# A causal depthwise convolution, on VectorE as tap products or on TensorE inside the input projection

**Trace summary.** How to read it: one execution, slowest core, us unless ns; L and a number is a source line. 1 busy time by engine, 2 the same in 40 slices (tenths; PEclk the granted TensorE clock), 3 DMA queues, 4 the chain that set the end, 5 groups by cost and what they waited for, 6 DMA issues and landing times.

```text
span 442.8 us, 3817 instructions; the slowest of 8 cores (437.2 to 442.8 us)
## 1 busy us (share of the span) xinstructions
PE 333.4 (75%) x1131; PEld 186.8 (42%) x1131; DVE 357.7 (81%) x537; ACT 218.6 (49%) x402; POOL 175.8 (40%) x131
## 2 busy tenths in 40 slices
PE   0885899959979969797988879824258737778776
PEld 0654666636637544454644444302223212233234
DVE  2399255894246686989998999999898799999996
ACT  1355767646716668675666567321015533333330
POOL 2025212575502004373231231342340867777771
PEclk9998999997998998988999999868569969999999
DMA  7900000000000000342415458442005576434200
GB/s 208 301 7 2 24 0 1 0 0 2 0 0 3 0 0 6 69 147 47 73 53 113 71 60 106 81 87 47 0 0 104 139 193 138 121 96 119 73 1 24
DMA packets 14661, 27.88 MB, mean 63 GB/s; under 512 B 1824, under 2 KB 3168, under 8 KB 14256
## 3 DMA queue, kind: packets, MB, share of 16 engines
q1 hardware_dynamic: 13584, 26.96, 27.1%
q10 hardware_dynamic: 1056, 0.67, 0.5%
HBM read 26.94 MB, written 0.69 MB: 62 GB/s over the span
## 4 chain that ended last, share of the span: by engine, by line
DVE 38%; PE 29%; issue 18%; ACT 6%; POOL 6%; DMA 2%; DVEq 0%; SPq 0%; POOLq 0%; ACTq 0%
DVE hst L1704 9%; PE bank L1143 8%; PE bank L1066 4%; DVE hst L1715 4%; POOL xs L671 4%; PE bank L1058 3%; PE bank L1060 3%; PE bank L1059 3%; DVE xs L1696 2%; DVE neg_max L1511 2%; DMA VO<-in_attn_o 2%; DVE m_g L1661 2%; PE bank L1105 2%; DVE hst L1565 1%; DVE xn L1450 1%
## 5 line engine op out<-in xcount | busy, mean ns | idle before, releaser
L671 POOL TENSOR_TENSOR xs<-xs,hst 128x512 f32<-128x512 f32 x32 | 41.7, 1303 | 105.1 <-DVE hst L1715 105.1
L1143 PE MATMUL bank<-PT,VO 128*128 128x512 f32 x128 | 67.9, 621 | 2.6 <-ACT PT L784 2.6
L1511 DVE TENSOR_REDUCE neg_max<-bank 128x1 f32<-128x512 f32 x64 | 43.7, 684 | 23.1 <-PE bank L1060 22.5
L832 ACT ACTIVATE Pb<-bank,neg_max 128x512 f32<-128x512 f32 x64 | 44.1, 689 | 32.8 <-DVE neg_max L1511 32.6
L659 POOL TENSOR_TENSOR Pb<-Pb,rsum 128x512 f32<-128x512 f32 x22 | 25.8, 1172 | 85.7 <-DVE rsum L1516 85.7
L1066 PE MATMUL bank<-ident,Pb 128*128 128x128 f32 x256 | 40.7, 284 | 16.1 <-DVE GT_lo L1477 15.5
L1058 PE MATMUL bank<-xnT_hi,GT_hi 128*128 128x512 f32 x64 | 47.0, 735 | 4.5 <-ACT Pb L832 2.9
L1066 PEld LDWEIGHTS bank<-ident,Pb 128*128 128x128 f32 x256 | 32.9, 147 | 34.2 <-issue 27.8
L784 ACT ACTIVATE PT<-bank 128x512 f32<-128x512 f32 x64 | 38.0, 594 | 10.4 <-PE bank L1066 10.0
L1704 DVE TENSOR_TENSOR_SCAN hst<-dA,dBx 128x1024 f32<-128x1024 f32 x16 | 41.2, 2574 | 0.3 <-ACT dA L920 0.3
L1704 DVE TENSOR_TENSOR_SCAN hst<-bank,dBx 128x1024 f32<-128x1024 f32 x16 | 36.4, 2277 | 0.0
(11 more groups left out here) (236 smaller groups left out, 727.5 us busy)
## 6 DMA issues: line engine op xcount, KB each, us to landing
BCs<-rows SPq DMA_DIRECT2D x26, 512.0 KB, 6.3
Pb<-rows SPq DMA_DIRECT2D x6, 512.0 KB, 4.9
wB<-rows SPq DMA_DIRECT2D x8, 256.0 KB, 4.6
PT<-rows SPq DMA_DIRECT2D x8, 256.0 KB, 6.8
W1T<-in_W SPq DMA_DIRECT2D x1, 1024.0 KB, 10.1
W2T<-in_W SPq DMA_DIRECT2D x1, 1024.0 KB, 12.7
W3T<-in_W SPq DMA_DIRECT2D x1, 1024.0 KB, 15.3
VO<-in_attn_q SPq DMA_DIRECT2D x1, 576.0 KB, 6.5
```

The costliest lines, as they stand in the source:

```text
L671: pool.tensor_tensor(y[:, 1, :], y[:, 1, :], hst[:, k % 2, 1, :], ALU.add).then_inc(y_added.sem, 1)
L832: act.activation(Pb[:, p % 4, :], lg_bank(f"s{p}", a)[:], ACT.Exp, bias=neg_max[:, p % 4:p % 4 + 1], accum_out=psum_row[:, p % 4:p % 4 + 1 ...
L1143: ins = pe.matmul(YA[:], VO[:, m, h * P:(h + 1) * P], PT[:, h % 2, m, :], start=(h == 0 and m == 0), stop=(h == NH - 1 and m == NT - 1))
L1511: dve.tensor_reduce(neg_max[:, s % 4:s % 4 + 1], lg_bank(f"s{s}", a)[:], AX.X, ALU.max, negate=True).then_inc(max_ready.sem, 1)
```

**Old kernel.**

- three runs, us: 442.72, 444.57, 450.24 (median 444.57)
- profiled execution, us: 444.62
- span of its slowest core, us: 442.8 (cores 437.2 to 442.8)
- TensorE matmul busy, us: 333.4 (75%)
- VectorE busy, us: 357.7 (81%)
- ScalarE busy, us: 218.6 (49%)
- GpSimd busy, us: 175.8 (40%)
- chain that ended last: DVE 38%, PE 29%, issue 18%, ACT 6%, POOL 6%, DMA 2%

**Computes.**

```python
xz = jnp.einsum('bsd,ed->bse', xn, in_w)              # 512 tokens, 128 -> 2 x 256
xi, z = jnp.split(xz, 2, axis=-1)
xc = jnp.pad(jnp.transpose(xi, (0, 2, 1)), ((0, 0), (0, 0), (d_conv - 1, 0)))     # d_conv = 4
xc = conv_general_dilated(xc, conv_w, ..., feature_group_count=d_inner) + conv_b
xs = silu(xc)
xp = einsum('bsd,ed->bse', xs, xproj_w)               # delta, B and C come from xp
...
h = dA_t * h + dBx_t;  y_t = einsum('bdn,bn->bd', h, C_t)       # 16 states, scan over the tokens
y = (y + xs * D) * silu(z)
...
w_e = sum(probs * (top_i == e));  out = out + y_e * w_e         # expert weights per token
```

**Patch.** The causal convolution is computed by the input projection itself: for each half four products accumulate in a PSUM bank, each with the projection weights scaled by one tap (`convW`) and with `xm` shifted by that tap (`xm_pad` has three zero columns in front). ScalarE reads the bank twice, with the bias: once plain, once through tanh. `xpad`, the tap products and their semaphores are gone. The tap weights go through memory at the start (`rows_dram`), are broadcast to all partitions and multiplied into `convW` by GpSimd. For the last batch the expert weights are transposed into attention's bank YA in place of H1. The interleaving lists are new.

```diff
-B_PROLOGUE = (..., ("xmT", "g_copy"), ("xi", "g_first"), ("xpad", "g_second"),
-        ("taps_1", "gexp", "z"), ("taps_2", "ztanh"), ("taps_3",), ("conv_tanh", "weights", "sz"), (), ("xs",), ("dt", "xp"),
-        ("dt_abs",), ("dt_exp", "wT"), ("dt_log", "w_rows"), ("delta",), ("u",))
-STEPS_AFTER = (2, 3, 3, 4, 5, 5, 6, 7, 7, 8, 8, 9, 10, 10, 11, 12, 12, 13, 15, 16, 18, 20, 22, 23, 25, 27, 29, 30, 32, 34, 36, 37, 39, 39, 39, 39)
+B_PROLOGUE = (..., ("xmT", "g_copy"), ("xi0", "g_first"), ("xi1", "conv0", "g_second"),
+        ("conv1", "gexp", "z0"), ("z1", "ztanh", "xs"), ("weights", "sz"), ("dt", "xp"), ("dt_abs",), ("dt_exp", "wT"),
+        ("dt_log", "w_rows"), ("delta",), ("u",))
+STEPS_AFTER = (2, 3, 3, 4, 5, 5, 6, 7, 8, 8, 9, 10, 10, 11, 11, 13, 15, 17, 19, 20, 22, 24, 26, 28, 30, 31, 33, 35, 37, 39, 39)
 TAIL = (...,
-        "si", "g_first", "b_epi1", "xmT", "xi", "mg", "g_second", "gexp", "xpad", "w1", "sres", "weights", "w_rows", "taps_1",
-        "wT", "ztanh", "taps_2", "w2", "z", "w3", "w1", "mg", "sz", "taps_3", "w3", "conv_tanh", "w2", "si", "w2", "si", "xs",
-        "mg", "dt", "xp", "dt_abs", "w3", "mg", "w3", "dt_exp", "dt_log", "b_out", "delta", "u")
+        "si", "g_first", "b_epi1", "xmT", "xi0", "mg", "xi1", "g_second", "gexp", "conv0", "sres", "weights", "conv1", "z0", "w1", "wT",
+        "z1", "w_rows", "ztanh", "xs", "w2", "w3", "w1", "mg", "sz", "dt", "xp", "w3", "w2", "si", "w2", "si",
+        "mg", "dt_abs", "w3", "mg", "w3", "dt_exp", "dt_log", "b_out", "delta", "u")
...
+            sp.dma_start(convW[:], rows_dram[0:2, :].rearrange("(b a) (k c) -> b (a k) c", b=1, k=KC // 2).broadcast_to([P, KC, DI])).then_inc(wb_loaded, 16)
...
             def halve_weights():
-                for half in (inT[:, DI:2 * DI], cw_c[:], cb_c):
-                    pool.tensor_scalar(half, half, 0.5, None, ALU.mult).then_inc(halved, 1)
+                for half in (inT[:], cb_c):
+                    pool.tensor_scalar(half, half, 0.5, None, ALU.mult).then_inc(in_halved, 1)
+                pool.wait_ge(in_halved, 2)
+                pool.tensor_tensor(convW[:], convW[:], inT[:, 0:DI].rearrange("p (a c) -> p a c", a=1).broadcast_to([P, KC, DI]),
+                                   ALU.mult).then_inc(halved, 1)
...
-                    elif kind == "b_pro" and n == "taps_2" and b == LAST:
+                    elif kind == "b_pro" and n == "xs" and b == LAST:
                         for e in range(NE):
                             weigh(e, b)
...
-                if n == "xpad":
-                    ...
-                        act.activation(cv[:, m, :], xpad[:, m, 0:S], ACT.Identity, scale=cw_c[:, m, 0:1], bias=cb_c[:, m:m + 1])
+                if n in ("conv0", "conv1"):
+                    ...
+                    act.activation(cv[:, m, :], bank[:], ACT.Identity, bias=cb_c[:, m:m + 1])
+                    act.activation(th[:, m, :], bank[:], ACT.Tanh, bias=cb_c[:, m:m + 1]).then_inc(free.sem, 1)
-                if n == "conv_tanh":
-                    act.activation(th[:], cv[:], ACT.Tanh).then_inc(conv_tanh.sem, 1)
...
-                    pe.matmul(H1[:], inT[:, 0:P], xmT[:], start=True, stop=True).then_inc(h1_full.sem, 1)
-                    pe.matmul(H2[:], inT[:, P:2 * P], xmT[:], start=True, stop=True).then_inc(h2_full.sem, 1)
+                    bank, full, m = (H1, h1_full, 0) if n == "xi0" else (H2, h2_full, 1)
+                    for k in range(KC):
+                        ins = pe.matmul(bank[:], convW[:, k, m * P:(m + 1) * P], xm_pad[:, k:k + S], start=(k == 0), stop=(k == KC - 1))
...
                 if n == "wT":
-                    h1_fill("wT", b)
+                    if b < LAST:
+                        h1_fill("wT", b)
+                    bank, full = (YA, w_turned) if b == LAST else (H1, h1_full.sem)
...
-            def taps(ks, b, c):
-                ...
-                        ins = dve.scalar_tensor_tensor(out=cv[:, m, :], in0=xpad[:, m, k:k + S], scalar=cw_c[:, m, k:k + 1],
-                                                       in1=cv[:, m, :], op0=ALU.mult, op1=ALU.add)
```

More of the change, by code:

```diff
@@ L50 @@
 GATES_PER_STEP = 4
-B_PROLOGUE = (("xn2T", "sres"), ("zn",), ("znT", "gates"), ("xmT", "g_copy"), ("xi", "g_first"), ("xpad", "g_second"),
-        ("taps_1", "gexp", "z"), ("taps_2", "ztanh"), ("taps_3",), ("conv_tanh", "weights", "sz"), (), ("xs",), ("dt", "xp"),
-        ("dt_abs",), ("dt_exp", "wT"), ("dt_log", "w_rows"), ("delta",), ("u",))
-STEPS_AFTER = (2, 3, 3, 4, 5, 5, 6, 7, 7, 8, 8, 9, 10, 10, 11, 12, 12, 13, 15, 16, 18, 20, 22, 23, 25, 27, 29, 30, 32, 34, 36, 37, 39, 39, 39, 39)
+B_PROLOGUE = (("xn2T", "sres"), ("zn",), ("znT", "gates"), ("xmT", "g_copy"), ("xi0", "g_first"), ("xi1", "conv0", "g_second"),
+        ("conv1", "gexp", "z0"), ("z1", "ztanh", "xs"), ("weights", "sz"), ("dt", "xp"), ("dt_abs",), ("dt_exp", "wT"),
+        ("dt_log", "w_rows"), ("delta",), ("u",))
+STEPS_AFTER = (2, 3, 3, 4, 5, 5, 6, 7, 8, 8, 9, 10, 10, 11, 11, 13, 15, 17, 19, 20, 22, 24, 26, 28, 30, 31, 33, 35, 37, 39, 39)
 X1_AT = 15
@@ L212, in program @@
         h2_uses = ["znT", "xi1", "z1", "dt"] + [f"h2_{k}" for k in range(NU_FIRST)]
-        h1_tail = ["xn2T", "gates", "xi0", "wT", "z0", "xp"]
+        h1_tail = ["xn2T", "gates", "xi0", "z0", "xp"]
         h1, h1_tail, h2 = ({u: i + 1 for i, u in enumerate(us)} for us in (h1_uses, h1_tail, h2_uses))
@@ L352, in program @@
         z_tanh = Sem("z_tanh", 2)
-        first_tap, conv_ready = Sem("first_tap", NHALF), Sem("conv_ready", 1)
-        conv_tanh = Sem("conv_tanh", 1)
         xs_ready = Sem("xs_ready", 1)
@@ L362, in program @@
         vln_ready = Sem("vln_ready", 1)
-        decay_zeroed = plain("decay_zeroed")
+        decay_zeroed, w_turned, w_copied = plain("decay_zeroed"), plain("w_turned"), plain("w_copied")
         delta_ready = Sem("delta_ready", NHALF)
@@ L375, in program @@
         ybT_ready = Sem("ybT_ready", 1)
-        dve_b = Sem("dve_b", 23)
+        dve_b = Sem("dve_b", 21)
         dve_x = Sem("dve_x", 3)
@@ L388, in program @@
         st_full, st_free, st_done = plain("st_full"), plain("st_free"), plain("st_done")
-        w_hi_ready = plain("w_hi_ready")
+        w_hi_ready, taps_saved = plain("w_hi_ready"), plain("taps_saved")
         dve_s, wq_ready, halved = plain("dve_s"), plain("wq_ready"), plain("halved")
+        in_halved = plain("in_halved")
         ident = sb("ident", [P, P])
@@ L408, in program @@
         W3T = sb("W3T", [P, NE, 2, P])
-        cw_c = sb("cw_c", [P, NHALF, KC])
+        convW = sb("convW", [P, KC, DI])
         cols_c = sb("cols_c", [P, 2 + 4 * NHALF])
@@ L444, in program @@
         xn2T = [sb("xn2T", [P, S]), xn.rearrange("p t d -> p (t d)")]
-        xmT = sb("xmT", [P, S])
-        xpad = sb("xpad", [P, NHALF, KC - 1 + S])
+        xm_pad = sb("xm_pad", [P, KC - 1 + S])
+        xmT = xm_pad[:, KC - 1:]
         hst = sb("hst", [P, 2, NHALF, S])
@@ L536, in send_weights @@
             def send_weights(b):
-                sp.wait_ge(h1_free.sem, h1_free.now(b, h1_at(b, "wT")))
+                sp.wait_ge(w_copied, 1)
                 sp.wait_ge(w_loaded.sem, w_loaded.before(b))
@@ L584, in _ @@
             sp.dma_start(o_in, attn_o).then_inc(wa_loaded, 16)
-            for dst, src in ((inT, in_wT), (xpT, xproj_wT), (dtT, dt_wT), (owT, out_wT), (cw_c, conv_w), (cols_c, cols), (A_raw, A_log),
+            tap_rows = rows_dram[0:2, :].rearrange("a (k h p) -> (a k) h p", k=KC // 2, h=NHALF)
+            for h in range(NHALF):
+                sp.dma_start(tap_rows[:, h, :], conv_w[:, h, :].rearrange("p k -> k p"),
+                             allow_slow_non_contiguous=True).then_inc(taps_saved, 16)
+            for dst, src in ((inT, in_wT), (xpT, xproj_wT), (dtT, dt_wT), (owT, out_wT), (cols_c, cols), (A_raw, A_log),
                              (WgT, WgT_in), (W1T, w1T), (W2T, w2T), (W3T, w3T)):
                 sp.dma_start(dst[:], src).then_inc(wb_loaded, 16)
+            sp.wait_ge(taps_saved, 16 * NHALF)
+            sp.dma_start(convW[:], rows_dram[0:2, :].rearrange("(b a) (k c) -> b (a k) c", b=1, k=KC // 2).broadcast_to([P, KC, DI])).then_inc(wb_loaded, 16)
             load(1)
@@ L604, in _ @@
                 pool.memset(rank[:, :, e:e + 1], float(NE - e)).then_inc(consts_ready, 1)
-            pool.memset(xpad[:, :, 0:KC - 1], 0.0).then_inc(consts_ready, 1)
+            pool.memset(xm_pad[:, 0:KC - 1], 0.0).then_inc(consts_ready, 1)
             pool.memset(dA[:, :, :, 0:1], 0.0).then_inc(consts_ready, 1)
@@ L856, in b_pro @@
                     act.activation(xmT[:], H2[:], ACT.Identity, bias=lnb_c, scale=lng_c).then_inc(h2_free.sem, 1)
-                if n == "xpad":
[L858 to L863, removed]
+                if n in ("conv0", "conv1"):
+                    m, bank, full, free, use = ((0, H1, h1_full, h1_free, h1_at(b, "xi0")), (1, H2, h2_full, h2_free, h2["xi1"]))[int(n[-1])]
+                    if b and m == 0:
```

(47 more changed lines are left out.)

**Outcome.** Run time went up by 5.1%.

The changed kernel took 466.5 us (median of four runs, 465.55 to 467.63); the kernel before, beside it, 444.44 us. The ratio is 1.051, 95% interval 1.047 to 1.055: slower by 22 us, outside the range of the prediction.

What follows compares the result with a forecast made beforehand. It took TensorE and VectorE as about equally loaded in the threaded prologue, VectorE as bounding its scans, and GpSimd's chain as setting the tail. Sum: -1 + 1.3 + 0.5, about +0.8 us: 445.3 us, range 438.5 to 451.5.

Steps and rivals of the forecast that it cites:

- The start: Batch 0's attention: GpSimd multiplies a tile of 2048 columns into the tap weights between its softmax divisions, +0.5 us.
- The threaded stretch: Batch 0's state space prologue and scans between batch 1's attention steps: prologue 1 to 3 us earlier, scans dearer, about -1 us.
- the gain from the two attention steps that leave the prologue: Batch 0's prologue: two attention steps fewer, worth at most 6.8 us of TensorE's 44.0 us for some thirteen steps.
- The price of the steps in the scans: Scans behind batch 0's prologue, bounded by VectorE: the two attention steps moved there cost 1.5 to 2 us.
- The price of the six products: Threaded stretch, on TensorE: six more products at up to 1.0 us each, so 5 to 6 us.
- The last batch: Tail, batch 1's prologue almost alone: expert weights' transpose about 4 us later, slack eats half, +1 to +2 us or nothing.
- the six extra products ahead of the transpose: Tail, on TensorE: they make the expert weights' transpose start about 4 us after 332.1 us, moving GpSimd's eight products back.
- The strongest way to the other side: VectorE bounds the threaded stretch, the tail's weighing keeps its place: 4.2 us saved twice, 436.5 us; over 2% faster: 0.13.

**Why the prediction was wrong.**

**The start: foretold +0.5 us, measured +12. This is the main cause.** The step that failed is the pricing of the start by GpSimd's multiplication of the taps alone. That multiplication is indeed nearly free: it took 2.34 us, over 1024 columns and not the 2048 named, and with the tap weights loaded as contiguous rows it delayed no division of the softmax. What feeds it was put at nothing, without a reason. The change moves the tap weights through memory as single 4-byte values, and that transfer was seen for 40.5 us; the broadcast behind it took 16.7 more, and GpSimd, which takes its list in order, stood 17.95 us before it at a place where two softmax divisions were queued behind. TensorE then waited 12.05 us for a division. It is shown from three sides: the same load put in front of the old kernel alone cost 11.9 us (440.05 to 451.9); contiguous rows in place of the 4-byte values took 11.65 off the changed kernel (458.45 to 446.8); and with the slow transfers kept, moving only their readers later, GpSimd's wait by ten attention steps, took 11.0 off (to 447.45). The diff carried the warning in plain words, `allow_slow_non_contiguous=True`.

**The threaded stretch** (batch 0's second layer, its prologue and then its scans, between batch 1's attention steps): **foretold -1 us, measured about +4.6** on one core of each kernel (the prologue 52.8 to 54.7, the scans 129.3 to 132.1), and about +4 in the medians over eight cores (182.5 to 186.4 for the two together). The step that failed is the gain from the two attention steps that leave the prologue: they were priced at up to 6.8 us of TensorE's time, so that the prologue would end 1 to 3 us earlier. It took 1 to 2 us more. With the two steps put back, on the kernel with contiguous rows, the prologue did not grow (56.0 to 53.4), TensorE's wait there for the softmax's exponentials fell from 6.9 to 0.7 us, and the whole took 3.4 us less, each set against the kernel before beside it (446.8 to 442.6 as the spans stand). The steps fit where TensorE had waited; its granted clock rose with them, from 0.94 to 1.00, and what each of the two gave is not shown. The price of the steps in the scans, 1.5 to 2 us, was meant rightly but was nearer 3.

The price of the six products held: with one product for each half in place of four, the kernel with contiguous rows had a prologue shorter by 4.8 us on one core (56.0 to 51.2) and by 5.3 in the medians, against 5 to 6 in the sum. But with the two steps back, prologue and scans together took 183.0 us against 182.5 before the change (medians over the cores with a mean granted clock of at least 0.90). So the move of the convolution to TensorE cost next to nothing in this stretch; the loss came with the new interleaving.

**The last batch: foretold +1 to +2 us, measured +2.1** on one core (35.0 to 37.1 from its tokens `xm` to GpSimd's first state product) and +2.4 in the medians. The size came out, the reason only in part. The transpose of the expert weights came 11.2 us after `xm` in place of 7.3, so 3.9 later where 4 were foretold, and about half of that was left at the first state product. But the delay was put down to the six extra products ahead of the transpose, and with these left out, on the kernel with contiguous rows, it still came 10.2 us after `xm`, against 11.5 with them. They account for some 1.3 us. The new order also puts the product for the gate `z` ahead of the transpose, and without the six products TensorE stood 2.67 us before that one, until ScalarE had read the convolution's bank. That 4 us came out is thus partly luck.

**The strongest way to the other side** that the prediction named, VectorE bounding the threaded stretch so that the kernel ends faster, was looked for in the wrong place. It asked which engine bounds that stretch; the time was lost 80 us earlier, in batch 0's attention, of which the prediction gave no rows.

Together, on cores with a mean granted clock of at least 0.90, the changed kernel is 19.2 us slower: about 12 from the weights' way in, 4 in the threaded stretch, 2 in the last batch; 1 more lies ahead of the first softmax division, where the cores of one kernel differ by 3. The other 3 of the 22 us first measured go with the lower granted clock in those runs (means of 0.86 to 0.87 on nearly every core), and were not traced to the change.

**What to carry to other kernels.**

Price how a new constant gets to the engines before pricing the arithmetic that it saves: count the contiguous pieces of each transfer, and find the first instruction that waits for the last of them, and what stands behind that instruction on its engine. A one-off step in an in-order list costs its wait and not its length, so its place is worth as much as its speed: ten attention steps later, 11.0 of some 12 us were gone with the transfer as slow as before. And steps moved out of a stretch save nothing where the engine only waits in their place: two attention steps put back into the prologue made it no longer.

**What the runs showed of the hardware.**

Two transfers of 2 KB each, together 1024 values of 4 bytes, were in flight for 40.5 us, while 1 MB of expert weights took 10.1 us from issue to landing before the change. They also held up what was issued behind them: the same 1 MB then took 24.4 us, and 11.5 with the contiguous rows. From 11.6 to 23.2 us the DMA engines were busy for 90% of the time or more and moved 2 GB/s. The profile's count of packets under 512 B rose from 1824 to 2728, and was 1696 with the rows, 1032 fewer than with the 4-byte values. The Trainium skill says on "DMA: Bandwidth & Descriptors", under "Rules for kernel authors", that a non-contiguous last dimension is lowered to one descriptor per element and should be rearranged; the trace agrees, with those 1032 small packets for 1024 values, and the rearranged form took 11.65 us off the whole kernel. The same section of the Trainium skill advises to issue a transfer early and to wait for it late; the late wait alone was worth 11.0 us here.
